# A polynomial interaction layer on eight cores: the number of idle TensorE passes ahead of the first selections and ahead of the first chunk

**Profile.** The page is one execution under the profiler, slowest core; times in us unless marked ns, Lnnn a source line. Parts: engine busy times, 40 slices in busy tenths (PEclk is TensorE's granted clock), DMA queues, the critical chain, the costliest instruction groups (busy, mean ns, idle before and its releaser), DMA issues.

```text
span 89.9 us, 1643 instructions; the slowest of 8 cores (87.9 to 89.9 us)
## 1 busy us (share of the span) xinstructions
PE 86.2 (96%) x496; PEld 65.4 (73%) x496; DVE 66.7 (74%) x217; ACT 51.6 (57%) x162; POOL 64.1 (71%) x73
## 2 busy tenths in 40 slices
PE   5999999999999999999999999999999999999980
PEld 5964544554588887888888788788888888878670
DVE  4482563888068999799798699599779868989521
ACT  3672265950398388378658737928837856931310
POOL 1285898999708988968958887995995896987000
DMA  1989999999994000000000000000000000000010
GB/s 35 153 252 233 292 320 321 335 328 292 359 324 160 21 4 0 0 0 15 0 0 4 7 0 0 0 0 0 4 0 0 0 0 0 0 4 7 0 28 8
DMA packets 3521, 7.88 MB, mean 88 GB/s; under 512 B 682, under 2 KB 1258, under 8 KB 3384
## 3 DMA queue, kind: packets, MB, share of 16 engines
q1 hardware_dynamic: 3460, 7.69, 28.8%
q10 hardware_dynamic: 52, 0.08, 0.2%
HBM read 7.67 MB, written 0.10 MB: 86 GB/s over the span
## 4 chain that ended last, share of the span: by engine, by line
PE 91%; DMA 3%; POOL 1%; DVE 1%; issue 1%; ACT 0%; DVEq 0%; POOLq 0%
PE vbank L317 9%; PE vbank L318 9%; PE vbank L319 9%; PE l1bank L287 8%; PE sbank L315 7%; PE sbank L314 7%; PE sbank L313 7%; PE Sbank L287 7%; PE Sbank L335 3%; DMA xrow<-xrows 3%; PE vbank L315 3%; PE vbank L314 3%; PE vbank L313 3%; PE l1bank L354 3%; PE vbank L278 2%; PE vbank L354 2%
## 5 line engine op out<-in xcount | busy, mean ns | idle before, releaser
L551 DVE SCALAR_TENSOR_TENSOR acc<-vbank,xcol,acc 128x128 f32<-128x128 f32 x168 | 46.0, 342 | 6.5 <-PE vbank L319 6.0
L437 ACT ACTIVATE prod<-sbank,xcol 128x128 f32<-128x128 f32 x128 | 36.4, 370 | 16.7 <-PE sbank L315 16.4
L617 POOL TENSOR_TENSOR prod<-prod,prod 128x512 f32<-128x512 f32 x24 | 31.0, 1293 | 6.2 <-ACT prod L437 3.8
L317 PE MATMUL vbank<-w1h,x1l 128*128 128x512 f32 (+1 forms) x37 | 15.6, 421 | 0.0
L318 PE MATMUL vbank<-w1h,x1h 128*128 128x512 f32 (+1 forms) x37 | 14.1, 380 | 0.0
L319 PE MATMUL vbank<-w1l,x1h 128*128 128x512 f32 (+1 forms) x37 | 14.1, 380 | 0.0
L607 POOL TENSOR_TENSOR w1l<-w1raw,w1h 128x512 fp32r<-128x512 f32 (+1 forms) x10 | 12.2, 1254 | 0.5 <-ACT w1h L387 0.4
L313 PE MATMUL sbank<-w1h,x1h 128*128 128x512 f32 x29 | 11.7, 404 | 0.0
L315 PE MATMUL sbank<-w1h,x1l 128*128 128x512 f32 x29 | 11.4, 393 | 0.0
L314 PE MATMUL sbank<-w1l,x1h 128*128 128x512 f32 x29 | 11.4, 392 | 0.0
L630 POOL TENSOR_TENSOR prod<-prod,acc 128x256 f32<-128x256 f32 x7 | 5.2, 737 | 5.2 <-DVE acc L551 4.1
(11 more groups left out here) (81 smaller groups left out, 113.0 us busy)
## 6 DMA issues: line engine op xcount, KB each, us to landing
w1raw<-w SPq DMA_DIRECT2D x9, 256.0 KB, 8.4
w2raw<-w SPq DMA_DIRECT2D x4, 512.0 KB, 14.9
xd<-xdiag SPq DMA_DIRECT2D x1, 1280.0 KB, 11.9
w2raw<-w SPq DMA_DIRECT2D x1, 448.0 KB, 16.8
w0pair<-w SPq DMA_DIRECT2D x1, 384.0 KB, 6.6
w0pair<-w SPq DMA_DIRECT2D x2, 128.0 KB, 3.5
w0pair<-w SPq DMA_DIRECT2D x1, 256.0 KB, 5.1
w1raw<-w SPq DMA_DIRECT2D x1, 192.0 KB, 8.8
```

The lines of the kernel that those rows point to most:

```text
L317: pe.matmul(out, l, wh, start=True, stop=False)
L437: op = act.activation(out[:, e * M:(e + 1) * M], sbank[k % RING][:, e * M:(e + 1) * M], ACT.Copy, scale=xcol[:, j * F + f + e:j * F + f + ...
L551: op = dve.scalar_tensor_tensor(a, src, x, a, ALU.mult, ALU.add)
L617: pool.tensor_tensor(p[:, :], o[:, :], p[:, :], ALU.add).then_inc(adds_done[j], 1)
```

**Starting point.**

| | us |
|---|---|
| median time of 3 runs | 91.70 |
| lowest | 91.69 |
| profiled execution, its own time | 91.7 |
| its span, slowest core (core 2) | 89.9 |
| spans of the eight cores | 87.9 to 89.9 |
| TensorE matmul busy in the slowest core | 86.2 (96%) |
| VectorE, ScalarE, GpSimd busy | 66.7, 51.6, 64.1 |

**Computes.**

```python
x0 = xk = inputs                     # (512, 39, 16)
for W in (f0, f1, f2):               # (39*39,128), (128*39,128), (128*39,128)
    z = einsum('bfd,bgd->bfgd', x0, xk).reshape(b, f * g, d)
    xk = einsum('bpd,pm->bmd', z, W)
    outs.append(xk)
result = concatenate(outs, axis=1).sum(axis=-1)
```

**Modification.** The number of idle passes ahead of the first three selections is 37 in place of 33, and the number in the gap between them and the first chunk is six in place of three. Each pass still is one 128x128 by 128x128 bf16 matmul on zeros. Nothing else differs.

```diff
-WARM, WARM_GAP, WARM_COLS = 33, 3, 128
+WARM, WARM_GAP, WARM_COLS = 37, 6, 128
```

**Effect.** Run time went down by 1.3%.

The median is 90.48 us (six executions, 90.23 to 90.75) against 91.69 us before (six executions, five of them 91.44 to 91.86 and one at 103.73); the ratio is 0.987, with a 95% interval of 0.984 to 0.990. The kernel is 1.3% faster. The profiled execution took 90.75 us, with a slowest span of 89.0 us.

What follows compares the result with a forecast made beforehand. Ahead of the first chunk the kernel was taken as bound by TensorE and its clock, timed by the slowest core. Core 3's 88.4 us plus about 0.2 for pushed selections plus 1.8 gave 90.4 us, range 89.9 to 92.3.

Steps and rivals of the forecast that it cites:

- The slowest core runs its first chunks at 1.2 GHz, for no work of its own: Start of core 2 (89.9 us): clock stays at 1.2 GHz, first two chunk matmuls take 2.04 us against 1.10 on core 0.
- Keeping the engine at work through both gaps cures it: Ahead of selections and first chunk: added passes let no core start chunks at 1.2 GHz, leaving core 3 slowest, 88.4 us.
- The price at the low clock: Cores still at 1.2 GHz: four front passes make selections 0.32 us late, three gap passes add 0.32 us more.
- The sum: Whole kernel: slowest span of 88.6 us plus 1.8 gives 90.4 us, 1.4% below before.
- the push: Ahead of the first chunk: passes at the low clock push the selections, adding about 0.2 us to the slowest core.
- the launch: Outside the core spans: the run's own time of 91.7 us lies 1.8 us above the slowest span.
- The rival: Some core still rises only during the chunks, the seven passes being pure delay: 91.7 + 0.64 = 92.3 us; no separate chance given.

**Why the prediction was right, and where its steps missed.**

The kernel before loses its time to a core, or several of the eight, that is late to reach TensorE's full clock of 2.4 GHz. In 26 of 31 executions at least one core had a span of 89.3 us or more (38 of 248 cores), while the others stood near 88.1 us; in the five without one the kernel took 90.13 to 90.63 us. With the change no core of 48 ran late, and the time is 90.48 us instead of 91.69. That is the main cause of the outcome, and the passes ahead of the selections bring it: with 37 of them and the gap left at three, the kernel took 90.26 us, with no late core of 32.

- *The slowest core runs its first chunks at 1.2 GHz, for no work of its own.* Right. On the slowest core before, the first two chunk matmuls took 2.04 us, on others 1.10; on the same core after, 1.09 us. Which cores are late changes from execution to execution. The Trainium skill (TensorE: Matmul & The Clock Gate, "What's actually happening") says that the low clock is the default and that activity releases it, and that the moment isn't tied to the kernel's start. The traces agree with the last: by the duration of their matmuls, cores with one program and nearly one start reached 2.4 GHz anywhere from about 4 us to after 9 us.
- *Keeping the engine at work through both gaps cures it.* The mechanism is right, and it is activity, not delay: with the first selections made to start later and TensorE idle meanwhile (0.65 us of pause on a late core), 42 of 80 cores ran late and the time rose to 91.96 us. But the step named both gaps alike, and they aren't. The four passes ahead of the selections suffice. The three more in the gap, done alone, left 9 of 80 cores late (11% against 15% before, which these counts can't tell from no change), and 90.92 and 91.52 us in two sets. A late core there had worked without a shown pause from 4.93 us into its chunks; only the 0.24 us ahead of that were idle. The gap isn't harmless: with none of its three passes 24 of 80 cores ran late and the time rose to 93.25 us. Three passes had filled it well enough.
- *The price at the low clock: 0.32 us for the front passes and 0.32 us more for the gap.* Both too large, since the idle time that the passes fill was read too small. The prediction took it from the end of the row of passes, 4.70 us, to the first selection, 4.81. But passes start 107 ns apart and each lasts 0.31 us in the trace, so the last one starts at 4.39 us and the next matmul could start at 4.50: 0.31 us were idle, not 0.11. Four passes of 0.43 us in all then push by 0.12. Measured, the first selection moved from 4.81 to 4.94 us on the slowest core before, with the clock low up to there in both kernels. In the gap, a late core of the kernel with only the gap lengthened started its chunks 2.20 us after its selections, a late core before 2.11 us: 0.09 us for three passes that take 0.32, as the chunk waited for VectorE's product anyway. With the full change that second price wasn't paid on the slowest core of before: it had 2.4 GHz in the gap, and its chunks waited 0.19 us for VectorE.
- *The sum, 88.4 us plus 0.2 for the push, plus 1.8 for the launch, is 90.4 us.* Measured 90.48. The slowest span of the six executions was 88.4 to 89.0 us, with 88.65 as the median, so 88.6 was the right size, in part by luck. The 0.2 us stood in the sum without a source and below the prediction's own price of 0.32 or 0.64 us, by which it would have been 90.5 to 90.8; and the push of 0.13 us isn't all that is in it. The slowest core of the profiled execution, at 89.0 us, had waited for a weight load that landed at 17.0 us; another core with nearly the same start of its chunks (7.18 against 7.16 us) took 88.5 us. The push does exist, and it shows when it is exaggerated: on cores at the low clock in their first selection, the chunks started at 7.21 to 7.29 us with 41 passes ahead and at 6.91 to 7.04 with 37, and the kernel took 90.49 us.
- *The rival: a core still rises during the chunks, and the time is 92.3 us.* It didn't happen in 48 cores. Its price was too high by the step above, but a kernel that only lengthens the gap does show its condition, at 91.5 to 91.8 us in its executions with a late core.

What stays open: why some cores at 1.2 GHz with a shown pause of 0.08 to 0.23 us still rose ahead of the chunks in the execution before and another with 0.11 us didn't; whether the four passes help because they close the pause or because they are more work, as no run separates the two; and what TensorE does in the spans of 91.2 to 91.6 us that only the kernel without gap passes has. That the gap passes add nothing on top of the front passes is not measured side by side: 90.48 and 90.26 us come from different sets.

**What to carry to other kernels.**

When a program on all cores is timed by its slowest core, compare the first microseconds of that core with those of the others, matmul by matmul: a factor of two in like matmuls at the start was the clock here, and a rare event on one core becomes the rule for eight (15% of cores, 26 of 31 executions). Idle passes ahead of the first real work should end no earlier than its data is there: with 33 passes ahead and three or six in the gap, late cores showed pauses of only 0.11 to 0.24 us ahead of it, and a late core took 89.9 us against 88.1 of the others (medians). Read idle time between pipelined matmuls from start to start, less the usual distance, since a row's end counts work that the next matmul overlaps. Test each place by itself and count late cores over executions, because a median of a few can fall on either side.

**What the runs showed of the hardware.**

- A core that had reached 2.4 GHz during its passes fell back after pauses of 0.59 us ahead of its selections and 0.44 us ahead of its first chunk, in the kernel without gap passes. It ran at half clock from about 7.2 to 10.6 us (granted clock 0.59, 0.50, 0.50, 0.70 in the four stretches from 7 to 11 us), for a span of 89.8 us against 88.0 of undisturbed cores. That such pauses bring the fall is a reading and no threshold: in the kernel with the longer pause, one core paused 0.67 and 0.58 us and kept 2.4 GHz.
- The granted clock column shows such a fall, but not the low clock ahead of the first rise. For another core of the kernel without gap passes, whose first two chunk matmuls took 2.04 us, the column reads 1.00 in all windows from 3 to 12 us, the slow stretch included. Three of them (stretch, PE busy and count, granted clock, DMA share, GB/s):

```profile
7.00:8.00 1.00, 1.00 (x3) 1.00 0.84 209
8.00:9.00 1.00, 1.00 (x2) 1.00 1.00 315
9.00:10.00 1.00, 1.00 (x3) 1.00 1.00 318
```

  For the start of a kernel the durations of like matmuls tell the clock, and the column doesn't.
- Passes of 128 columns at 1.2 GHz start 107 ns apart and last 0.31 us each in the trace, so the next matmul can start about 0.2 us ahead of the end that a row of them shows.
